# Attention and experts in groups of two graphs, three groups in flight, with the experts' last layer on fp32 operands

**Profiler page.** How to read it: one execution, slowest core, us unless ns; L and a number is a source line. 1 busy time by engine, 2 the same in 40 slices (tenths; PEclk the granted TensorE clock), 3 DMA queues, 4 the chain that set the end, 5 groups by cost and what they waited for, 6 DMA issues and landing times.

```text
span 2969.8 us, 45704 instructions
## 1 busy us (share of the span) xinstructions
PE 2391.3 (81%) x15374; PEld 1771.6 (60%) x15374; DVE 1678.6 (57%) x3630; ACT 1015.4 (34%) x1975; POOL 1889.1 (64%) x1899
## 2 busy tenths in 40 slices
PE   5637989999999999635796979787887979797967
PEld 2316777777777777523564656565565656565644
DVE  3552333333333333166777787777777777878733
ACT  2441111111111111031453635454544454453625
POOL 3217777777777777457675767676766666676702
PEclk9657999999999999858898989899998989898979
DMA  7544444444444444367545454555454555546400
GB/s 177 169 133 118 131 130 131 130 131 130 131 130 130 131 131 130 106 210 213 151 140 165 125 167 138 153 145 167 138 159 139 149 146 148 156 132 178 115 14 8
DMA packets 188540, 410.45 MB, mean 138 GB/s; under 512 B 32343, under 2 KB 103989, under 8 KB 187945
## 3 DMA queue, kind: packets, MB, share of 16 engines
q0 software_dynamic: 107328, 321.62, 37.6%
q1 hardware_dynamic: 79606, 79.37, 8.9%
q10 hardware_dynamic: 1442, 7.33, 1.0%
HBM read 370.16 MB, written 38.00 MB: 137 GB/s over the span
## 4 chain that ended last, share of the span: by engine, by line
PE 32%; DVE 9%; issue 7%; POOL 4%; ACT 2%; DMA 1%; DVEq 0%; ACTq 0%; POOLq 0%
PE banks L1843 22%; PE banks L1827 9%; POOL kv_rows L1549 3%; DVE kv_rows L1658 2%; DVE x_tile L1797 1%; DVE prod L1681 1%; POOL parts L1568 1%; DVE score_raw L1686 1%; PE banks L1815 1%; DMA kv_rows<-kv_table,kv_stage 1%; ACT parts L1636 1%; ACT wide L1635 1%; PE banks L1865 1%; ACT actT L1603 1%; DVE actT L1701 0%
## 5 line engine op out<-in xcount | busy, mean ns | idle before, releaser
L1549 POOL DMA_INDIRECT kv_rows<-kv_table,kv_stage x800 | 827.6, 1035 | 313.8 <-issue 209.7
L766 POOL DMA_INDIRECT rows<-hn_table,src_stage x800 | 758.1, 948 | 276.6 <-issue 240.9
L894 PE MATMUL banks<-w_parts,agg 128*125 128x384 f16 x4320 | 758.6, 333 | 0.0
L894 PEld LDWEIGHTS banks<-w_parts,agg 128*125 128x125 f16 x4320 | 588.0, 140 | 111.6
L1827 PE MATMUL banks<-kv_rows,hot_node 128*125 128x264 f32 x1600 | 447.1, 428 | 128.4 <-DVE kv_rows L1658 100.7
L823 DVE TENSOR_TENSOR agg<-banks,agg 128x450 f16<-128x450 f32 x200 | 125.2, 626 | 576.2 <-ACT agg L783 576.2
L1827 PEld LDWEIGHTS banks<-kv_rows,hot_node 128*125 128x125 f32 x1600 | 320.8, 208 | 212.8 <-issue 141.5
L1568 POOL TENSOR_TENSOR parts<-wide,parts 128x500 f16<-128x500 f32 x200 | 242.9, 1225 | 301.0 <-ACT parts L1636 300.3
L783 ACT ACTIVATE agg<-banks 128x450 f16<-128x450 f32 x200 | 111.7, 559 | 722.2 <-PE banks L880 722.2
L1635 ACT ACTIVATE wide<-banks,bn_bias,bn_scale 128x500 f32<-128x500 f32 x320 | 244.9, 765 | 233.5 <-PE banks L1843 229.2
L880 PE MATMUL banks<-hot,rows 128*128 128x108 f16 (+2 forms) x3200 | 214.8, 222 | 130.2 <-DMA rows<-hn_table,src_stage 130.2
(11 more groups left out here) (217 smaller groups left out, 2126.1 us busy)
## 6 DMA issues: line engine op xcount, KB each, us to landing
rows<-hn_table,src_stage POOLq DMA_INDIRECT x800, 4.0
kv_rows<-kv_table,kv_stage POOLq DMA_INDIRECT x800, 3.8
kv_table<-kvo SPq DMA_DIRECT2D x40, 250.0 KB
hot_nodeT<-turned_one_hots SPq DMA_DIRECT2D x80, 125.0 KB
relation_weights<-res SPq DMA_DIRECT2D x12, 576.0 KB
weights_back<-relation_weights SPq DMA_DIRECT2D x9, 768.0 KB, 9.6
x_in<-in_x POOLq DMA_DIRECT2D x10, 500.0 KB, 14.6
hn_table<-hl SPq DMA_DIRECT2D x10, 500.0 KB
```

The costliest lines, as they stand in the source:

```text
L766: p.indirect_dma_start(out=rows[b % RING][:, k, :], out_offset=None, in_=t["tab"], in_offset=bass.IndirectOffsetOnAxis(ap=stage[q][:, col: ...
L894: m = e.matmul(cps[g % 2][h][0:GN, 0:HC], agg[g % 2][:, pa, kc, r, :], w[:, r, kc, pw, h * HC:(h + 1) * HC], start=(first == 0), stop=(fir ...
L1549: p.indirect_dma_start(out=kv[b % RK][:, k, :], out_offset=None, in_=t["kv"], in_offset=bass.IndirectOffsetOnAxis(ap=stage[h][:, col:col + ...
```

**Timings so far.**

| | before |
|---|---|
| median of 3 runs | 2976.37 us |
| the profiled execution's own time | 2971.82 us |
| its span in the profile | 2969.8 us |
| TensorE busy (mean granted clock of the run 0.902) | 2391.3 us, 81% |
| GpSimd busy | 1889.1 us, 64% |
| VectorE busy | 1678.6 us, 57% |
| ScalarE busy | 1015.4 us, 34% |

**Computes.**

```python
# graph attention (Q, K, V come from an earlier relational convolution)
score = jnp.sum(K[src] * Q[dst], axis=-1, keepdims=True)
score = jnp.exp(jnp.clip(score / np.sqrt(dh), -10.0, 10.0))
wV = jax.ops.segment_sum(score * V[src], dst, num_segments=N)
z = jax.ops.segment_sum(score, dst, num_segments=N)
h1 = (wV / (z + 1e-06)).reshape(N, D) @ O_w + O_b
h2 = graph_norm(h1, gn2_w, gn2_b, gn2_ms)           # over the 125 nodes of a graph
x = x + jax.nn.relu(h2 @ ffn1_w + ffn1_b) @ ffn2_w + ffn2_b
# eight dense experts, mixed by a softmax router
r = layernorm(x)
w = softmax(r @ Wr + br)
h = relu(bn1(einsum('bfd,edh->bfeh', r, W1) + b1))
h = relu(bn2(einsum('bfeh,ehk->bfek', h, W2) + b2))
y = einsum('bfeh,ehd->bfed', h, Wo) + bo
x = x + einsum('bfed,fe->bfd', y, w)
```

**Modification.** Groups have two graphs (250 rows), so a dense product of both halves of the features fits one PSUM bank. Each dense stage has a bank of its own: one for the front (attention rows to the up layer), one for rows (down, transposes, router, bias), and one for each expert layer. Each engine has a table of slots that runs over three bodies of ten blocks: while body s + 3 does its edges, groups s + 2, s + 1 and s are at ages 0, 1 and 2 of their dense work. Each engine has three counting semaphores in place of one. Rows, sums and expert buffers are separate tiles. The last expert layer keeps its weights and its input in fp32, one matmul in place of three, so ScalarE writes one output for layer 2 and VectorE makes no remainder of it. The remainders of layer 1 and of up are one GpSimd instruction over 500 columns for both halves.

```diff
-TG = 4
+TG = 2
...
-CHAIN = [f"l{n + 1}_{t - n}" for t in range(NX + 2) for n in range(3) if 0 <= t - n < NX]
-WHEN = {"attnT": 4, "o": 6, "up_0": 9, "up_1": 10, "down": 13, "rowsT": 16, "route": 18, "l1_0": 18, "l1_1": 19, "mixT": 20,
-        "l2_0": 21, "l1_2": 22, "l2_1": 23, "l3_0": 24, "bo_0": 24}
-for _n, _x in enumerate(CHAIN[6:]):
-    WHEN[_x] = 25 + _n * 14 // 18
...
+HALVES = 2 * BS
+LAYERS = {f"l{n + 1}_{e}": 33 + 2 * e + 3 * n for e in range(NX) for n in range(3)}
+PE_AT = {"attnT": 4, "o": 7, "up_0": 17, "up_1": 19, "down": 23, "rowsT": 28, "route": 32, "mixT": 36, "bo": 40, **LAYERS}
+ACT_AT = {"attnT": 5, "o": 8, "gn_std": 11, "gn_hi": 14, "up_0": 18, "up_1": 20, "ln_std": 26, "rowsT": 29, "mix_exp": 34,
+          "mixT": 37, **{x: n + 1 for x, n in LAYERS.items() if x[:2] != "l3"}}
...
+POOL_AT = {"up_0": 19, "up_1": 21, **{x: n + 2 for x, n in LAYERS.items() if x[:2] == "l1"}}
...
-        pair = [t["psum"][:, 4:6, :], t["psum"][:, 6:8, :], t["psum"][:, 0:1, :]]
+        BANK = {"front": ps[7], "rows": ps[0], "l1": ps[4], "l2": ps[5], "l3": ps[6]}
...
+            def body(edges, *groups):
+
+                for slot in range(HALVES):
+                    if edges is not None:
+                        edges_step(edges, slot // 2, slot % 2)
+                    for age in (2, 1, 0):
+                        for p in in_order(at):
+                            if at[p] == slot + HALVES * age and groups[age] is not None:
+                                product(groups[age], p)
...
-            schedule(None, lambda b, h: edges_step(0, b, h), None, late)
-            with eng.Fori(0, NS - 2) as i:
-                schedule(i, lambda b, h: edges_step(i + 1, b, h), product, late)
+            body(0, None, None, None)
+            body(1, 0, None, None)
+            body(2, 1, 0, None)
+            with eng.Fori(0, NS - 4) as i:
+                body(i + 3, i + 2, i + 1, i)
+            body(NS - 1, NS - 2, NS - 3, NS - 4)
...
+            body(None, NS - 1, NS - 2, NS - 3)
+            body(None, None, NS - 1, NS - 2)
+            body(None, None, None, NS - 1)
...
-            pieces.append(([a[n][e].rearrange("(k p) o -> p k o", p=128) for n in ("W1", "W2", "Wo")], KC * D,
+            pieces.append(([a[n][e].rearrange("(k p) o -> p k o", p=128) for n in ("W1", "W2")], KC * D,
...
+                    if n < NX:
+                        sp.dma_start(k["w3"](n), a["Wo"][n].rearrange("(k p) o -> p k o", p=128)).then_inc(last_loaded, 16)
...
-                    for m in range(KC):
-                        p.wait_ge(AC.sem, AC.at(s, f"{q}_{m}"))
-                        p.tensor_tensor(parts_of(q)[:, 1, m], wide_of(q)[:, m], parts_of(q)[:, 0, m], ALU.subtract).then_inc(PO.sem, 1)
+                    p.wait_ge(*AC.at(s, q))
+                    p.tensor_tensor(parts_of(q)[:, 1], wide_of(q), parts_of(q)[:, 0], ALU.subtract).then_inc(PO.sem(q), 1)
...
-                    elif p[:2] == "l2":
-                        for m in range(KC):
-                            wait(AC, f"{p}_{m}")
-                            inc(v.tensor_tensor(parts_of(p)[:, 1, m], wide_of(p)[:, m], parts_of(p)[:, 0, m], ALU.subtract))
...
                     else:
-                        ex = int(p[3:])
-                        wait(DV, f"l2_{ex}_lo1")
+                        free(DV, lambda n: f"l3_{n}_add")
+                        wait(AC, f"l2_{ex}")
                         for g in range(TG):
                             for k in range(KC):
-                                m = parts3(bk[0:GN, g // 2, (g % 2) * D:(g % 2 + 1) * D],
-                                           lambda pa: parts_of(f"l2_{ex}")[:, pa, k, g * GN:(g + 1) * GN],
-                                           lambda pw: we[:, ex, 2, k, pw, :], k == 0, k == KC - 1)
+                                m = e.matmul(bk[0:GN, g * D:(g + 1) * D], wide_of(f"l2_{ex}")[:, k, g * GN:(g + 1) * GN],
+                                             w3(ex)[:, k, :], start=(k == 0), stop=(k == KC - 1))
```

More of the change, by code:

```diff
@@ L1231 @@
[L1231 to L1236, removed]
@@ new lines @@
+DVE_AT = {"attnT": 6, "g_stats": 9, "g_sums": 10, "g_scale": 12, "g_out": 13, "g_low": 15, "x1": 24, "r_stats": 25, "r_out": 27,
+          "rowsT": 30, "logit": 33, "mix": 35, "mixT": 38, "bo": 41,
+          **{x: n + 1 for x, n in LAYERS.items() if x[:2] == "l3"}}
+POOL_AT = {"up_0": 19, "up_1": 21, **{x: n + 2 for x, n in LAYERS.items() if x[:2] == "l1"}}
+in_order = lambda at: sorted(at, key=lambda x: at[x])
+FRONT = ("attnT", "o", "up_0", "up_1", "gn_std", "gn_hi", "g_stats", "g_sums", "g_scale", "g_out", "g_low")
@@ new lines @@
+PE_OF = {x: [x] for x in in_order(PE_AT)}
+ACT_OF = {x: [x] for x in in_order(ACT_AT)}
+ACT_OF.update({"attnT": ["attnT_hi"], "o": ["o_out"], "rowsT": ["rowsT_hi"], "mixT": ["mixT_hi"]})
+DVE_OF = {x: [x + "_add"] if x[:2] in ("l3", "bo") else [x] for x in in_order(DVE_AT)}
+DVE_OF.update({"attnT": ["attnT_lo"], "g_stats": ["gn_st"], "g_sums": ["gn_mv", "gn_a", "gn_b", "gn_c", "gn_d"],
+               "g_scale": ["gn_e", "gn_f", "gn_g", "gn_h"], "g_out": ["gn_out"], "g_low": ["gn_lo"],
+               "x1": ["x_bias", "x1"], "r_stats": ["ln_st", "ln_mv"], "r_out": ["ln_rstd", "ln_out"], "rowsT": ["rowsT_lo"],
+               "logit": ["logit", "lmax", "lsub"], "mix": ["lsum", "lrec", "mix"], "mixT": ["mixT_lo", "mix_d"]})
@@ new lines, with __init__, at, before @@
+POOL_OF = {x: [x + "_lo"] for x in in_order(POOL_AT)}
+class Chains:
+    def __init__(self, sems, of):
+        kind = lambda p: "front" if p in FRONT else "experts" if p[:2] in ("l1", "l2", "l3") else "rows"
+        self.chains = {n: Steps(sems[n], [x for p in of if kind(p) == n for x in of[p]]) for n in sems}
+        self.kind = kind
+        self.place = {x: c for c in self.chains.values() for x in c.names}
+    def at(self, s, name):
+        return self.place[name].sem, self.place[name].at(s, name)
+    def before(self, s, name):
+        return self.place[name].sem, self.place[name].before(s)
+    def sem(self, p):
+        return self.chains[self.kind(p)].sem
@@ L1397, in attend @@
         attn = sb("attn", [GN, TG, D], F32)
-        xt = sb("x_tile", [GN, TG, D], F32)
+        xa = sb("x_tile", [GN, TG, D], F32)
+        xb = sb("x_sum", [GN, TG, D], F32)
         actT = sb("actT", [128, 2, KC, TT], F16)
[L1400 to L1404, removed]
+        rowT = sb("rowT", [128, 2, KC, TT], F16)
+        wide = sb("wide", [128, 2, KC, TT], F32)
+        rows = sb("rows_normed", [GN, TG, D], F32)
+        wideb = sb("wide_experts", [128, 4, KC, TT], F32)
+        upper = sb("up_parts", [128, 2, 2, KC, TT], F16)
+        parts = sb("parts", [128, 2, 2, KC, TT], F16)
         mT = sb("mix_parts", [128, 2, GN], F16)
@@ L1423, in attend @@
         x_loaded, stored, ticks = sem("x_loaded"), sem("out_stored"), sem("ticks2")
[L1424 to L1427, removed]
+        three = lambda n: {k: sem(f"{n}_{k}_steps") for k in ("front", "rows", "experts")}
+        PE, AC, DV, PO = (Chains(three(n), of) for n, of in (("tensor", PE_OF), ("scalar", ACT_OF), ("vector", DVE_OF),
+                                                             ("pool", POOL_OF)))
@@ L1438, in attend @@
[L1438 to L1441, removed]
+        BANK = {"front": ps[7], "rows": ps[0], "l1": ps[4], "l2": ps[5], "l3": ps[6]}
+        bank_of = lambda p: BANK["front" if p in FRONT else p[:2] if p[:2] in BANK else "rows"]
+        turned = lambda bk: bk[:, 0:KC * TT].rearrange("p (k t) -> p k t", k=KC)
@@ L1442, in attend @@
+        adds = [p + "_add" for p in in_order(DVE_AT) if p[:2] in ("l3", "bo")]
         CW, CQ = RK, 2
         def wide_of(p):
-            n = 0 if p[:2] == "l1" or p == "up_0" else 2
-            return wide[:, n:n + 2, :]
+            if p[:2] == "up":
+                return wide[:, int(p[3])]
+            return wideb[:, 2 * (int(p[1]) - 1) + int(p[3:]) % 2]
         def parts_of(p):
             if p[:2] == "up":
-                return parts[:, int(p[3])]
-            return parts[:, 2 * (int(p[1]) - 1) + int(p[3:]) % 2]
@@ L1454, in schedule @@
[L1454 to L1465, removed]
+                return upper[:, int(p[3])]
+            return parts[:, int(p[3:]) % 2]
@@ new lines, in earlier, with stream @@
+        def earlier(eng, s, steps, name):
+            if general:
+                eng.wait_ge(*steps.before(s, name))
+            elif not (isinstance(s, int) and s == 0):
+                eng.wait_ge(*steps.at(s - 1, name))
+        def stream(eng, edges_step, product, at):
+            def body(edges, *groups):
[6 more added lines that the diff above has]
+                                product(groups[age], p)
@@ L1467, in stream @@
             if general:
                 with eng.Fori(0, NS) as i:
-                    schedule(i, None, product, late)
+                    for p in in_order(at):
+                        product(i, p)
                 return
```

(144 more changed lines are left out.)

152 lines of the change are left out of this document (65 added, 87 removed).

**After the run.** Faster: a run takes 7.4% less time than it did.

The changed kernel takes 2758.31 us (2755.69 to 2760.11, 4 runs) against 2978.37 us (2973.31 to 2980.93, 4 runs) for the kernel before on the same chip: a ratio of 0.9262, 95% interval 0.9246 to 0.9278.

The account below looks back on a forecast made before the run. TensorE was taken to set the pace, 140 us of work per four graphs. The last stretch was to go from 1,664 us to 1,530 (54, 58, 65, 17 x 72.5, 120), 134 us less: 2,842 us, range 2,775 to 2,925.

Parts of the forecast that it names:

- That overlap would take most of TensorE's idle time: Loop: with three groups in flight, one group's front runs between experts of the two before; 72.5 us per pair.
- TensorE's work, 140 us per four graphs: Loop: about 131 us busy at clock 0.90, plus about 3 us for narrower products and 6 us for the last layer.
- the narrower matmuls: Dense products on TensorE: 228 of 500 columns become 456 of half the width, about +3 us per four graphs.
- The round of two graphs: Loop after the change: 72.5 us per pair, from 70 us of TensorE work per pair.
- before: first edge product to the end: Kernel before: 107 us of edges alone, 9 x 157.5, and 140 of tail, 1,664 us.
- after: first three bodies: Start of the changed loop: 54 us of edges alone, then 58 and 65 with part of the dense work.
- after: 17 full rounds: Changed loop with three groups in flight: 17 rounds of 72.5 us each.
- The tail, 120 us: End of the changed kernel: three draining bodies take 120 us.
- GpSimd below TensorE: Loop: GpSimd needs 80 x 1.29 + 20 x 1.25 = 128 us per four graphs, below TensorE's 140.
- The fp32 last layer: Last expert layer on TensorE: 192 fp16 matmuls (21.9 us) become 64 fp32 ones (27.6 us), +6 us per four graphs.
- The route to slower: Loop: in-order engines wait as before, TensorE stays 83% busy; 84 us per pair, about 3,035 us; slower 0.11.

Follow-up runs that it names:

- GpSimd relieved: Changed kernel with GpSimd's fp16 remainders of up and layer 1 computed for 8 of every 250 rows only, the rest zero: 2755.23 us, ratio to before 0.9252.

**Why the prediction was off.**

The main cause of the measured outcome: groups of graphs now overlap. The dense work of a group begins with a serial front (attention rows transposed, output layer, norm, up, down, row norm), in which TensorE had waited for the other engines; now three groups are in flight, and the experts of the two older ones fill the front of the newest. TensorE's idle time per four graphs fell from 25.5 to 4.4 us. The number that shows it is that of the changed kernel with its slots squeezed so that only one group is in flight: 3259.07 us against 2758.31 us. The overlap is worth 501 us there, more than the whole gain of 220 us, because the smaller groups cost without it: four graphs then have two fronts in place of one and take 191.2 us, where the kernel before took 159.5. How much of the 501 us is due to that kernel's untuned slot table is not shown.

**That overlap would take most of TensorE's idle time: right.** The prediction left 5 us of idle per four graphs (145 us, 140 of them work); 4.4 were measured.

**TensorE's work, 140 us per four graphs: this is the term that was mis-sized.** It measured 131.8 us. The prediction took the busy time of the loop before, 131 us at a granted clock of 0.90, and added 9 us of new work. The new work was nearer: with the last layer put back on fp16 pairs TensorE has 3.0 us a pair less, 6.0 per four graphs, where 6 were forecast, and the narrower matmuls cost 0.7 us where 3 were. The loop before measured 134.0 us, so work priced that way would have come to 140.7 us. But those 134 us held a part at the lower level of the clock (1.2 GHz), and that part was itself a result of the idle stretches that the change removes. Four measurements show it:

- In the kernel before the clock is 1.00 in an expert stretch without a gap and 0.83 to 0.87 through the front; in the changed loop it is 1.00 throughout, at 96.8% busy.
- With one group in flight the changed kernel's own instructions keep TensorE busy 75.0 us a pair at clock 0.91, and 65.9 us at 1.00 with three groups.
- With the last layer put back on fp16 pairs, TensorE does the work of the kernel before with only the matmuls narrower, and is busy 125.7 us per four graphs at 1.00, where it was 134.0 at 0.92.
- With half of the last layer's sum left out and GpSimd holding the round, TensorE is busy 61.3 us a pair at 0.97; with GpSimd's subtractions cut short as well, 59.2 us at 1.00 (one run each).

So removing idle time paid twice, once for the gap and once for the slow matmuls around it: of the 23.3 us that four graphs gained, 21.1 are idle time, about 8.9 are the clock (an estimate, 134.0 and 6.7 less 131.8), and 6.7 went back into more work. The prediction read the 0.90 and kept the price of the work that went with it.

By the Trainium skill, page "TensorE: Matmul & The Clock Gate", section "Part 1: The HAM clock gate", idleness throttles the array to half rate and activity releases it. The traces agree: with one group in flight the clock is below 1.00 in the stretches with idle time and at 1.00 in the one without, and the changed loop kept 1.00.

The round of two graphs came to 68.1 us, where 72.5 were forecast, and over the 17 full rounds that is 75 of the 81 us by which the span of the changed kernel was missed:

| stretch, us | forecast | measured |
|---|---|---|
| before: first edge product to the end | 1,664 | 1,672.5 |
| after: first three bodies | 177 | 158 |
| after: 17 full rounds | 17 x 72.5 = 1,232 | 17 x 68.1 = 1,158 |
| after: last edge product to the end | 120 | 139 |

The first edge product starts at 1297.3 us before and at 1300.0 after, the last one at 2826.8 and 2615.7; the 158 us are 1315.7 less 1,158. The first and third rows of after miss by 19 us each, one low and one high, and it is luck that they cancel. The round before was 159.5 us and not 157.5.

**The tail, 120 us: mis-sized.** The part behind the last edge product went from 143.0 to 139.4 us. By the count of its matmuls it has the dense work of a little over five graphs, where it had a little over four, and TensorE is busy 123.7 of the 139.4 us, so it is mostly work. With half of the last layer's sum left out it took 122.8 us.

**GpSimd below TensorE: right, but nearer than the forecast, which gave it 64 us a pair.** It needs 66.1, from forty gathers of 1.36 us and ten subtractions of 1.16. With half of the last layer's sum left out, 6.9 us a pair less for TensorE, the round stopped at 67.0 us, with GpSimd full; with GpSimd's subtractions cut short too it went to 62.9 us (2654.4 us in all). With those cut alone next to nothing moved (2755.2 us). TensorE sets the pace and GpSimd follows within 1.1 us a pair.

**The fp32 last layer: a cost to TensorE, as forecast; left unsaid was that its worth depends on the overlap.** Put into the kernel before by itself it gained 11.5 us (2965.6 us). With fp16 pairs put back in the changed kernel, that kernel gained 21.4 us (2736.9 us), with VectorE then 94.4% busy. What made the layer pay in the kernel before is not shown.

**The route to slower:** that the engines would wait for one another as before did not come about. Each engine's program runs the products of three groups, and TensorE's waits in 955 us of the loop are 23.1 us for the weighted rows of an edge block and 7.5 us for the edge product.

**What to carry to other kernels.**

When engines run fixed programs and a work item starts with a serial front, try several items at different ages side by side (three here), each stage with buffers, a bank and a counter of its own. Making the items smaller so that several fit was a loss here without the overlap. When idle time is to go away, price TensorE's remaining work at the clock of a gap-free stretch, not at the mean of a loop with gaps. A trick that adds work on the busiest engine and spares the others (fp32 for pairs) should be tried again once that engine has no gaps left, because its sign can turn.

**What the runs showed of the hardware.**

GpSimd's subtractions slow VectorE. The edge one-hot compare of VectorE takes 366 ns on average in the changed kernel and 257 ns when GpSimd's subtractions are cut short. The median is 253 ns in both; it is the longest ones that differ, 1,234 ns against 324. This is not new with the change: in the kernel before the mean is 363 ns. GpSimd's gathers fall from 1,111 to 1,037 ns:

```profile
L1594 POOL DMA_INDIRECT kv_rows<-kv_table,kv_stage x800 | 889.0, 1111 | 250.1 <-issue 205.1 <-ACT kv_stage L1620 23.5 <-PE banks L1886 20.6
...
L1700 DVE TENSOR_TENSOR hot_node<-iota,loc_cols 128x100 f32<-128x100 f16 x200 | 73.2, 366 | 0.0
```

```profile
L1600 POOL DMA_INDIRECT kv_rows<-kv_table,kv_stage x800 | 829.4, 1037 | 340.3 <-issue 230.3 <-PE banks L1893 106.1 <-ACT kv_stage L1627 1.6
...
L1707 DVE TENSOR_TENSOR hot_node<-iota,loc_cols 128x100 f32<-128x100 f16 x200 | 51.4, 257 | 0.0
```

The first fence is the changed kernel, the second the one with GpSimd relieved (groups of instructions, whole span). The compare has the same shape and the same two inputs in both. By the Trainium skill, page "SBUF — State Buffer", section "Who interferes with whom", a VectorE instruction with two SBUF inputs contends with a GpSimd instruction that reads SBUF. The compare agrees; no run here isolates what lengthened the gathers.

The price of narrow matmuls is small: 250 columns behind a weight load of 128 columns took 0.107 us against 0.211 us for 500, with TensorE's weight loads busy 83% of the loop.
